# A graph layer with edge sums: first-stage transfers in pieces, and the order of two indirect transfers swapped

**Profile.** One profiled execution on the slowest core, in us unless ns is written; L12 is line 12 of the kernel. 1 busy time (PEld: TensorE's weight loads), 2 busy tenths in 40 slices (PEclk: granted clock), 3 DMA queues, 4 the chain that ended last, 5 costly groups with the idle time before them and its releaser, 6 DMA issues. The chain is left out here.

```text
span 2857.6 us, 54559 instructions
## 1 busy us (share of the span) xinstructions
PE 2521.3 (88%) x15779; PEld 1999.9 (70%) x15779; DVE 2112.2 (74%) x6600; ACT 1460.3 (51%) x3191; POOL 1585.2 (55%) x1629
## 2 busy tenths in 40 slices
PE   0441559999999999999999999999999999959998
PEld 0431538787787787777787778777777778746665
DVE  6652847777778778778778777777777777777775
ACT  3742635555555555555555555555555555433332
POOL 0100157777777777777777777777777777400000
PEclk9656769999999999999999999999999999969999
DMA  7367323333333333333333334333333333222221
GB/s 269 107 248 225 91 71 103 102 109 104 99 109 106 98 108 109 98 105 109 99 105 109 102 101 109 105 99 108 107 100 105 109 101 103 77 61 79 85 84 57
DMA packets 119020, 312.33 MB, mean 109 GB/s; under 512 B 28907, under 2 KB 42668, under 8 KB 118328
## 3 DMA queue, kind: packets, MB, share of 16 engines
q0 software_dynamic: 91808, 231.27, 29.6%
q1 hardware_dynamic: 26296, 79.53, 8.4%
q10 hardware_dynamic: 864, 0.92, 0.1%
HBM read 260.25 MB, written 38.45 MB: 105 GB/s over the span
## 5 line engine op out<-in xcount | busy, mean ns | idle before, releaser
L856 PEld LDWEIGHTS ps_sum<-hot,msg 128*128 128x128 f32 x7840 | 1062.4, 192 | 376.3 <-issue 347.0
L856 PE MATMUL ps_sum<-hot,msg 128*128 128x44 f32 (+1 forms) x7840 | 1124.3, 283 | 1.2 <-DVE msg L966 1.2
L717 POOL DMA_INDIRECT epay<-pay,ids x784 | 786.2, 1003 | 308.2 <-issue 187.4
L727 POOL DMA_INDIRECT got<-table,epay x784 | 769.3, 981 | 238.9 <-issue 235.2
L842 PE MATMUL ps_w<-wf,hT 128*128 128x512 f32 x1568 | 833.6, 614 | 0.1
L949 DVE SCALAR_TENSOR_TENSOR dot<-got,epay,dot 128x128 f32<-128x128 f32 x1568 | 449.7, 347 | 425.9 <-ACT dot L774 419.0
L781 ACT COPY ps_w<-bias 128x512 f32<-128x512 f32 x784 | 462.9, 591 | 283.4 <-DVE msg L966 270.7
L774 ACT ACTIVATE dot<-got,epay 128x128 f32<-128x128 f32 x784 | 250.3, 390 | 472.2 <-DMA got<-table,epay 433.0
L966 DVE TENSOR_TENSOR msg<-ps_w,got 128x384 f32<-128x384 f32 x784 | 425.4, 543 | 0.0
L964 DVE TENSOR_TENSOR msg<-ps_w,got 128x256 f32<-128x256 f32 x784 | 323.4, 413 | 11.0 <-PE ps_w L842 10.4
L842 PEld LDWEIGHTS ps_w<-wf,hT 128*128 128x128 f32 x1568 | 250.2, 195 | 8.1 <-issue 1.3
(11 more groups left out here) (176 smaller groups left out, 2646.1 us busy)
## 6 DMA issues: line engine op xcount, KB each, us to landing
node_sums<-zeros SPq DMA_DIRECT2D x1, 12588.0 KB, 54.2
node_sums<-in_edges SPq DMA_DIRECT2D x1, 12544.0 KB, 45.5
pay<-node_sums SPq DMA_DIRECT2D x1, 12544.0 KB, 33.7
epay<-pay,ids POOLq DMA_INDIRECT x784, 2.4
got<-table,epay POOLq DMA_INDIRECT x784, 3.6
x_t<-in_x SPq DMA_DIRECT2D x50, 250.0 KB
table<-table_rows POOLq DMA_DIRECT2D x50, 250.0 KB, 3.8
x<-in_x SPq DMA_DIRECT2D x25, 500.0 KB
```

The lines of the kernel that those rows point to most:

```text
L717: pool.indirect_dma_start(pay[gr.slot][:, t, :], None, a["pay"], bass.IndirectOffsetOnAxis(ap=ids4[gr.slot][:, t:t + 1], axis=0)).then_inc ...
L727: pool.indirect_dma_start(got[gr.slot][:, t, :, :].rearrange("p b c -> p (b c)"), None, a["table"], bass.IndirectOffsetOnAxis(ap=pay[gr.sl ...
L856: last = nc.tensor.matmul(acc[:, cols, :].rearrange("p b w -> p (b w)"), m[:, b, :], hots.rearrange("p b w -> p (b w)"), start=(t == 0 and ...
```

**Starting point.**

| what | value |
|---|---|
| median of 3 runs | 2859.38 us (2856.53 to 2869.9) |
| profiled execution | 2859.47 us, span 2857.6 us |
| TensorE busy over the span | 2521.3 us (88%) |
| VectorE busy | 2112.2 us (74%) |
| POOL busy | 1585.2 us (55%) |
| granted TensorE clock, 1000 to 2400 us | 1.00 |
| granted TensorE clock, 70 to 280 us | 0.60 to 0.66 |
| indirect transfers of POOL from 1000 to 2400 us | 1050, busy 1042.85 us |
| first stage | ends near 385 us |

**Computes.**

```python
xs = x[:, :C] @ (W_in2f_s / np.sqrt(C))                      # the table: 6250 rows of 4*128
xv = jnp.einsum('nci,cf->nfi', x[:, C:].reshape(n, C, 3), W_in2f_v) / np.sqrt(C)
sj, vj = xs[idx_j], xv[idx_j]                                # gathered for each edge
u = r_ij / jnp.linalg.norm(r_ij, axis=-1, keepdims=True)
h = shifted_softplus(f_ij @ Wf1 + bf1)
W = (h @ Wf2 + bf2) * rcut_ij[:, None]
...
x_ij = jnp.concatenate([m_s, m_v, m_w, m_t], axis=1)         # products of sj, vj, u and W
agg = jax.ops.segment_sum(x_ij, idx_i, num_segments=n)
...
x = x + _L0_gnn_ref(_layernorm(x), ...)
x = x + _L0_ffn_ref(_layernorm(x)[None], ...)[0]
```

**Modification.** In the first stage the load of the payload is cut into 16 pieces, queued one behind each load of x from the seventh on; its store is cut into 16 pieces in the same way, from tile 26 on; the clearing of `node_sums` is cut into 8 and moved behind the last load of x. In the sum stage POOL's loop body issues the gather of group g+2 before the fetch of group g+3 instead of after it.

```diff
+PIECES, CLEARS = 16, 8
+FIRST_PIECE, FIRST_STORE = 6, 26
...
-                dve.wait_ge(s_pay, 16)
+                dve.wait_ge(s_pay, 16 * PIECES)
...
+            def piece(n):
+                return slice(n * (TILES // PIECES), (n + 1) * (TILES // PIECES))
+
+            def load_piece(n):
+                sp.dma_start(pay[:, piece(n), :], a["edges"][:, piece(n), :]).then_inc(s_pay, 16)
+
+            def store_piece(n):
+                sp.dma_start(a["pay"].rearrange("(p j) r -> p j r", p=C)[:, piece(n), :], pay[:, piece(n), :]).then_inc(s_pay_out, 16)
+
             for i in range(RING):
                 load(i)
-            sp.dma_start(pay[:, :, :], a["edges"]).then_inc(s_pay, 16)
+                if i >= FIRST_PIECE:
+                    load_piece(i - FIRST_PIECE)
...
             for i in range(RING, NT):
                 normed.wait(sp, i - RING)
                 load(i)
-                if i == 26:
+                if i < FIRST_PIECE + PIECES:
+                    load_piece(i - FIRST_PIECE)
+                if i == FIRST_STORE:
                     sp.wait_ge(s_unit, 3)
-                    sp.dma_start(a["pay"].rearrange("(p j) r -> p j r", p=C), pay[:, :, :]).then_inc(s_pay_out, 16)
-                if i == 40:
-                    sp.wait_ge(s_pay_out, 16)
-                    sp.wait_ge(s_zeros, 1)
-                    sp.dma_start(keep["node_sums"][:, :, :].rearrange("p b n -> p (b n)").rearrange("p (a z) -> p a z", z=ZERO),
-                                 zeros[:, :].unsqueeze(1).to_broadcast([C, 4 * NP // ZERO, ZERO])).then_inc(s_cleared, 16)
+                if FIRST_STORE <= i < FIRST_STORE + PIECES:
+                    store_piece(i - FIRST_STORE)
+            sp.wait_ge(s_pay_out, 16 * PIECES)
+            sp.wait_ge(s_zeros, 1)
+            sums = keep["node_sums"][:, :, :].rearrange("p b n -> p (b n)").rearrange("p (a z) -> p a z", z=ZERO)
+            for n in range(CLEARS):
+                some = slice(n * (4 * NP // ZERO // CLEARS), (n + 1) * (4 * NP // ZERO // CLEARS))
+                sp.dma_start(sums[:, some, :], zeros[:, :].unsqueeze(1).to_broadcast([C, 4 * NP // ZERO // CLEARS, ZERO])).then_inc(s_cleared, 16)
             sp.wait_ge(s_wf1, 16 * 2 * TPG)
-            sp.wait_ge(s_cleared, 16)
+            sp.wait_ge(s_cleared, 16 * CLEARS)
...
                 def body(gr):
+                    if gr.later(2):
+                        gather(gr.later(2))
                     if gr.later(3):
                         fetch(gr.later(3))
-                    if gr.later(2):
-                        gather(gr.later(2))
                 over(pool, k, NG, 3, body)
```

More of the change, by code:

```diff
@@ L49 @@
 BATCH = 5
+PIECES, CLEARS = 16, 8
+FIRST_PIECE, FIRST_STORE = 6, 26
+assert TILES % PIECES == 0
 FREE = 1024
```

**Effect.** The kernel now needs 6.4% more time.

The changed kernel took 3045.23 us (3043.95 to 3046.59, 3 runs) against 2859.38 us: a ratio of 1.0641, 95% interval 1.0598 to 1.0683. It is 186 us slower; the forecast was 2974 us, 115 us slower, and the measured time stands at the upper end of the range (3045 us).

A forecast was written before the change was run, and what follows sets the result against it. The prediction took POOL's issue of indirect transfers to bound the sum stage: 2859 us, plus 190 for the waits over some 194 groups, less 75 in the first stage, gives 2974 us, between 2890 and 3045.

The forecast's parts named there:

- the direction: Whole kernel: the change makes it slower, chance 0.90, against 0.06 faster and 0.04 within 0.5%.
- the mechanism: Sum stage: the gather, issued straight behind the fetch of its indices, makes POOL wait for the landing in every group.
- A cost in proportion to the transfers put ahead of the fetch: Sum stage, rival in the experiments: the later fetch brings the payload to TensorE later, per transfer ahead; no chance given.
- POOL sets the pace: Sum stage: POOL alone sets the period; eight transfers and loop turn take 10.38 of 10.67 us a group.
- the size of the wait: Sum stage, POOL before each group's gather: 1.15 us, about 1.45 us with its usual 0.30 us after the release.
- What was given back: Sum stage: the wait for TensorE's turning of the payload, relaxed by a group, returns at most 0.29 us a group.
- The first stage: First stage: the pieces shorten ScalarE's 122.6 us of waits for rows of x; 75 us less, 40 to 110.
- The fear that the clearing, now last in its queue, might end the stage: First stage: the clearing begins only behind the last load of x, so its 54 us may end the stage.
- The clock: Sum stage, rival in the experiments: TensorE's granted clock fell and made the kernel slower; no chance given.

**Why the direction and the mechanism were right, and the loss was sized too small.**

- **The main cause.** The swap makes POOL wait in every group for a transfer that it has just issued. The four fetches of a group bring the indices of its four gathers. Before, four gathers and four fetches of other groups stood between a group's fetches and its gathers; after, nothing does. POOL then stood idle for 2.15 us before each group's first gather (358.3 us in 167 groups, released by the landing), where it is idle 0.30 us otherwise. The period of a group rose from 10.67 to 11.99 us, 257 us over the stage. With the swap alone, the first stage as it was, the kernel took 3109.0 us against 2862.0; with the old order and the pieces (the first-stage transfers cut up) it took 2796.6. What proves the wait is its dose: the changed kernel with one gather put between the fetch and the next group's gathers fell from 3045 to 2847 us, with two to 2745 us. A cost in proportion to the transfers put ahead of the fetch would have left 2980 and 2920 us.
- **POOL sets the pace.** The prediction counted eight transfers of 1.25 us and little else in a group of 10.67 us, so that any new wait of POOL would lengthen the period. That held: of the 1.85 us of new wait 1.32 show up in the period. With two gathers put behind the fetch, where POOL waits for no other engine, the period came down to 10.43 us, close to the 10.38 us that the prediction counted for the eight transfers and the turn of the loop. TensorE's busy share of 98.5% in the stage before (1379.11 of 1400 us) did not mean that POOL had slack.
- **The step that failed: the size of the wait.** The prediction took the median time from issue to landing of a fetch, 2.4 us, less the 1.25 us at which the next transfer would start anyway, and got 1.15 us, at most 1.45 with a usual 0.30 us on top. The measured wait is 3.10 - 1.25 = 1.85 us. The prediction took the 0.30 us that stands before each transfer as the price of a release; those rows are of waits that were already met. Between the median landing (2.3 us) and the start of the transfer that waited for it lie 0.8 us; in all 48 groups for which the trace after the change gives the landing of the last fetch, it is 0.77 us. The old trace had no row of a gather that really waited for a fetch; but a fetch released by TensorE's turn of the payload at 1013.38 us started at 1014.17, also 0.8 us later, though at the turn of the loop. With 1.85 us of wait and its own 0.29 us given back, the prediction's sum over 194 groups would have been 2859 + 303 - 75 = 3087 us; with the 0.53 us that were in fact given back it is 2859 + 256 - 75 = 3040 us. The wait and what is given back were both sized too small, and the two errors partly cancelled: that the forecast came as near as it did is in part luck.
- **What was given back** was put at up to 0.29 us a group, and was 0.53: the period before held 0.67 us above eight transfers of 1.25 us, the period after 0.14 us above eight transfers and the 1.85 us. One part is the wait of a fetch for TensorE's turning of the payload. With the pieces alone it was 48.1 us in 53 waits from 1000 to 2400 us; less the 0.30 us that stand before every transfer, this is 0.25 us in each of some 131 groups, and with two gathers put behind the fetch, where the wait is absent, the period is 0.24 us shorter. The prediction left part of this wait out, because it put all the idle time at the turn of the loop (0.85 us once in four groups) down to the turn, though the row names TensorE as the releaser; with two gathers behind the fetch, where TensorE releases none of them, no idle time before a fetch is over 0.54 us. The other part is busy time. The windows from 1000 to 2400 us, before and after (busy us of TensorE, its weight loads, VectorE, ScalarE and POOL, then the granted clock, DMA share, GB/s):

```profile
1000.00:2400.00 1400.00, 1379.11 (x9051) 1114.37 (x9050) 1101.35 (x3409) 778.95 (x1705) 1042.85 (x1050) 1.00 0.38 105
1000.00:2400.00 1400.00, 1298.95 (x8064) 1027.88 (x8062) 978.14 (x3032) 694.83 (x1518) 900.81 (x935) 0.96 0.34 93
```

A transfer of POOL took 0.993 us on average before and 0.963 us after, 0.24 us less over a group's eight. That the long transfers at the turn of POOL's loop now pass during the wait for the landing would explain this; no run shows it by itself.
- **The first stage** was put at 75 us less, 40 to 110. With the pieces alone the kernel was 65 us faster. ScalarE's wait for rows of x fell from 122.6 to 55.5 us, 67 us, as much as the first fetch moved, and its longest, behind the one 12.5 MB clearing, from 47.6 to 3.2 us. Before, its three longest waits (29.5, 28.9 and 47.6 us) ended at 72.0, 182.5 and 282.5 us, each about 2 us after one of the three 12.5 MB transfers had landed. How much the pieces of the load, those of the store and the moved clearing each brought, no run separates. The fear that the clearing, now last in its queue, might end the stage was not borne out: after the change the queue's own view shows its eight pieces issued from 241.93 us over 27.09 us and waited for another 25.3 us, to 294.3 us. POOL's last store of table rows was issued only at 299.95 us:

```profile
299.95 0.53 POOL L527 DMA_DIRECT2D table<-table_rows  x1 [0.34 <-ACT table_rows L588]
311.00 1.02 POOL L734 DMA_INDIRECT epay<-pay,ids  x1 [10.52 <-DVE ids L927]
```

- **The clock** is not the cause. The mean granted clock of TensorE in the sum stage fell from 1.00 to 0.96, but in the stretches at 0.93 and at 0.99 POOL issued 134 and 133 transfers in 200 us.
- **By the Trainium skill.** The Trainium skill's "DMA: Bandwidth & Descriptors", in the section "Two DMAs through the same engine are not ordered", says that an engine must wait on the first DMA's semaphore before it issues one that depends on it. This kernel does so, and the trace shows the price where nothing stands between the two: 3.10 us from issue to dependent issue. The section "Anatomy of one DMA — SWDGE (gpsimd) path" on the same page of the Trainium skill puts the fixed cost of such a DMA at about 2.0 us, mostly completion; the median landing of 2.3 us here agrees roughly, and the 0.8 us behind it are not in that figure.

**What to carry to other kernels.**

In a queue that sets the pace, the distance between a transfer and the one that reads its result must be at least the time from issue to dependent issue (3.10 us here, two and a half issues of 1.25 us), not merely the time to landing. Less distance is paid in every turn. More than needed can cost too, if what is put ahead then waits for another engine: the fetch between the second and the third gather beat both the fetch in front of all four (2797 us) and behind them (3045 us). A queue's idle time before an instruction whose wait was already met says nothing of what a real release will cost; look for a row in which the same engine was really held.

**What the runs showed of the hardware that was not expected.**

- From the start of an indirect transfer of POOL to the start of one that waits for it: 3.10 us, with a median landing of 2.3 us. The 0.8 us lie behind the landing as the trace records it: in 48 groups out of 48 the gather started 0.77 us after it. What POOL does in that time no run shows.
- With one gather between, the waiting gather of every eleventh group, 16 of them about 121 us apart from 587 to 2398 us, stood idle for 2.35 to 3.16 us, where the others stood for 0.9 us on average (134.9 us in 150 waits). Its rows had landed 2.93 us before it started, and nothing in the profile held it. The cause is open.
- The granted clock fell to a mean of 0.93 to 0.99 over 200 us although TensorE was busy for 181 to 189 of the 200 us; the mean mixes stretches at 2.4 GHz with stretches at 1.2 GHz. Before, with 98.5% busy, it stayed at 1.00.
